# Twice nine units with split rows, and another order of banks and fillers at the start of attention

## The edit

- Units 19 to 27 of both passes become split units, with the low part by GpSimd.
- The first two query sets of the first sequence are turned into banks 1 and 2 instead of the common one. The fillers behind each of them and behind the keys (3, 3 and 6) become six behind the second query set.
- Of the four copies of the first keys, VectorE takes two, under a semaphore of its own.
- Of the statistics that VectorE measures, the tiles 12 to 15 move from before the first rotation to behind the low part of the queries.
- Behind each of the first 22 blocks of scores (`m < NM`) stand as many fillers as the block has matmuls: 32 in all.
- At the start of the second pass there are four fillers instead of ten.

```diff
-WHOLE = (*range(SEG), *range(ROUTE, LIST + 1), *range(UNITS - SEG, UNITS))
+WHOLE = (*range(SEG), *range(ROUTE + 9, LIST + 1), *range(UNITS - SEG, UNITS))
 SPLIT = [n for n in range(UNITS) if n not in WHOLE]
-LOW_POOL = [n for n in SPLIT if n < ROUTE]
+LOW_POOL = [n for n in SPLIT if n < ROUTE + 9]
...
                         if f == 1:
-                            stay_awake(3, sg_s[0][:, 0:512], 10)
+                            stay_awake(3, sg_s[0][:, 0:512], 4)
...
                         def turn_q(b, i):
                             act.wait_ge(A["q_turned"], SETS * b + i + 1)
-                            act.copy(qt[b % 3][:, i, :], ps[:, BM, :]).then_inc(A["q_kept"], 1)
+                            bank = 1 + i if b == 0 and i < 2 else BM
+                            act.copy(qt[b % 3][:, i, :], ps[:, bank, :]).then_inc(A["q_kept"], 1)
...
-                            for g in range(NKV):
+                            for g in range(NKV if b > 0 else NKV // 2):
                                 last = act.copy(kt[b % 3][grp(g), g, :], ps[grp(g), BM, :])
...
-                        measure(range(2 * TPB, 4 * TPB))
+                        measure(range(2 * TPB, 3 * TPB))
...
                             if b == 0:
-                                measure(range(4 * TPB, TILES))
+                                dve.wait_ge(A["k_turned"], 1)
+                                dve.wait_ge(A["keys_zeroed"], 1)
+                                for g in range(NKV // 2, NKV):
+                                    last = dve.tensor_copy(kt[0][grp(g), g, :], ps[grp(g), BM, :])
+                                last.then_inc(A["k_half_kept"], 1)
+                                measure(range(3 * TPB, TILES))
...
                         def turn_q(b, i):
-                            odd_job(A["q_kept"], SETS * b + i + 1)
+                            bank = BM
+                            if b == 0 and i < 2:
+                                bank = 1 + i
+                            else:
+                                odd_job(A["q_kept"], SETS * b + i + 1)
...
-                            if b == 0 and i < 2:
-                                stay_awake(3)
+                            if b == 0 and i == 1:
+                                stay_awake(6)
...
                             mm.then_inc(A["k_turned"], 1)
-                            if b == 0:
-                                stay_awake(6)
...
                             if m % NM == 0:
                                 pe.wait_ge(A["q_kept"], SETS * b + 2 * half + 2)
                                 pe.wait_ge(A["k_kept"], b + 1)
+                                if m == 0:
+                                    pe.wait_ge(A["k_half_kept"], 1)
...
                             mm.then_inc(A["m_made"], 1)
+                            if m < NM:
+                                stay_awake(w)
```

More of the change, by code:

```diff
@@ L193, in build @@
             "ms_made", "logs_made", "roots_made", "rs_made", "rotated", "q_high", "q_low", "kn_made", "v_made",
-            "q_turned", "q_kept", "k_turned", "k_kept",
+            "q_turned", "q_kept", "k_turned", "k_kept", "k_half_kept",
             "m_made", "m_reduced", "m_turned", "m_kept", "m_placed", "s_made", "exp_made", "masked", "o_made", "o_kept",
@@ L1596, in turn_q @@
                             for t in range(TPB):
-                                mm = pe.transpose(ps[:, BM, t * P:(t + 1) * P],
+                                mm = pe.transpose(ps[:, bank, t * P:(t + 1) * P],
                                                   qn[:, t, NKV * i:NKV * (i + 1), :].bitcast(F32).rearrange("p g c -> p (g c)"), ident)
                             mm.then_inc(A["q_turned"], 1)
-                            if b == 0 and i < 2:
-                                stay_awake(3)
+                            if b == 0 and i == 1:
+                                stay_awake(6)
                         def turn_k(b):
```

## What the kernel has to compute

```python
x = x + 0.5 * _L0_ffn_ref(_layernorm(x, axis=-1), ...)
x = x + _L0_attn_ref(_layernorm(x, axis=-1), ...)
x = x + 0.5 * _L0_ffn_ref(_layernorm(x, axis=-1), ...)

# _L0_ffn_ref: 8 experts, top 2 of them for a row, and a shared part
gate = jax.nn.silu(jnp.einsum('ech,ehi->eci', xg, rg))
up = jnp.einsum('ech,ehi->eci', xg, ru)
eout = jnp.einsum('eci,eih->ech', gate * up, rd)
shared = jax.nn.silu(x @ sg) * (x @ su) @ sd
return shared + SCALE * routed.reshape(b, s, h)

# _L0_attn_ref: 16 heads of 8, 4 key heads, ternary weights, 8 sequences of 512
scores = jnp.einsum('bqhd,bkhd->bhqk', q, kr) * scale
scores = jnp.where(causal[None, None], scores, jnp.asarray(-jnp.inf, scores.dtype))
probs = jax.nn.softmax(scores, axis=-1)
y = jnp.einsum('bhqk,bkhd->bqhd', probs, vr).reshape(bsz, seqlen, dim)
return ternary_linear(rms_norm(y), w_proj)
```

## Baseline

| | |
|---|---|
| median of the runs | 968.91 us |
| profiled execution: own time, span | 970.15 us, 968.4 us |
| TensorE busy, share of the span | 908.3 us, 94% |
| VectorE busy | 683.5 us, 71% |
| ScalarE busy | 568.3 us, 59% |
| GpSimd busy | 434.2 us, 45% |
| granted clock of TensorE, mean | 0.989 |

### Its profile

One profiled execution on the slowest core, in us unless ns is written; L12 is line 12 of the kernel. 1 busy time (PEld: TensorE's weight loads), 2 busy tenths in 40 slices (PEclk: granted clock), 3 DMA queues, 4 the chain that ended last, 5 costly groups with the idle time before them and its releaser, 6 DMA issues. The chain is left out here.

```text
span 968.4 us, 16256 instructions
## 1 busy us (share of the span) xinstructions
PE 908.3 (94%) x5497; PEld 669.1 (69%) x5497; DVE 683.5 (71%) x1993; ACT 568.3 (59%) x957; POOL 434.2 (45%) x541
## 2 busy tenths in 40 slices
PE   4999999999997899999999999999799999999998
PEld 3666679999865565666565666655467766999985
DVE  6658968777688777777777777785244576777767
ACT  3666236666535568677767777755456423666652
POOL 2543027674415446464646464524233202777440
PEclk9999999999999799999999999999999999999999
DMA  9878302553060000000000000000042400255309
GB/s 300 258 253 313 91 24 80 187 189 122 28 173 1 2 1 2 3 2 2 2 2 2 2 2 2 2 2 2 20 167 86 121 6 12 71 189 192 129 28 260
DMA packets 83730, 80.64 MB, mean 83 GB/s; under 512 B 14400, under 2 KB 69440, under 8 KB 83648
## 3 DMA queue, kind: packets, MB, share of 16 engines
q1 hardware_dynamic: 74752, 55.08, 18.7%
q0 software_dynamic: 7424, 23.41, 7.3%
q10 hardware_dynamic: 1472, 1.12, 0.4%
HBM read 46.55 MB, written 32.77 MB: 82 GB/s over the span
## 5 line engine op out<-in xcount | busy, mean ns | idle before, releaser
L1520 DVE CUSTOM_DVE_ANT_0 a_unread<-ps,a_causal 128x128 bf16<-128x128 f32 (+3 forms) x512 | 232.2, 488 | 83.0 <-PE ps L1624 80.2
L533 ACT ACTIVATE silu<-ps 128x512 f32<-128x512 f32 (+1 forms) x256 | 132.4, 517 | 233.6 <-PE ps L1037 233.3
L845 DVE TENSOR_TENSOR h<-ps,silu 128x512 f32<-128x512 f32 (+1 forms) x256 | 151.1, 590 | 139.9 <-ACT silu L533 135.0
L1462 ACT ACTIVATE a_pm<-ps 128x1024 f32<-128x1024 f32 x160 | 163.5, 1026 | 58.8 <-PE ps L1643 57.3
L1624 PE MATMUL ps<-a_kt,a_qt 128*128 128x128 f32 (+3 forms) x512 | 159.4, 374 | 8.9 <-DVE a_negm L1520 6.2
L1624 PEld LDWEIGHTS ps<-a_kt,a_qt 128*128 128x128 f32 x512 | 85.3, 194 | 85.0 <-DVE a_negm L1520 56.7
L448 POOL DMA_INDIRECT first<-xn_rows,gidx x80 | 83.1, 1038 | 115.0 <-DVE gidx L803 91.2
L1387 POOL TENSOR_SCALAR_AFFINE_SELECT a_pm<-a_pm 128x512 f32<-128x512 f32 (+1 forms) x160 | 88.1, 563 | 94.2 <-ACT a_pm L1462 94.2
L1643 PE MATMUL ps<-a_qt,a_kt 128*128 128x128 f32 (+3 forms) x512 | 113.9, 334 | 3.2 <-DMA a_qt<-a_nmt 3.2
L461 POOL DMA_INDIRECT routed_rows<-second,sidx x80 | 79.8, 998 | 66.9 <-DVE second L867 45.6
L1657 PE MATMUL ps<-a_pm,a_v 128*32 128x512 f32 (+3 forms) x1024 | 94.8, 444 | 0.0
(11 more groups left out here) (258 smaller groups left out, 1752.7 us busy)
## 6 DMA issues: line engine op xcount, KB each, us to landing
routed_rows<-zero SPq DMA_DIRECT2D x16, 512.0 KB, 6.1
whi<-expert_parts SPq DMA_DIRECT2D x14, 512.0 KB
wlo<-expert_parts SPq DMA_DIRECT2D x14, 512.0 KB
expert_parts<-whi POOLq DMA_DIRECT2D x8, 768.0 KB, 4.5
expert_parts<-wlo POOLq DMA_DIRECT2D x8, 768.0 KB, 6.8
first<-routed_rows SPq DMA_DIRECT2D x20, 256.0 KB, 5.1
xn_rows<-xn SPq DMA_DIRECT2D x16, 256.0 KB, 3.5
whi<-expert_parts SPq DMA_DIRECT2D x14, 256.0 KB
```

Source lines behind the costliest of these rows:

```text
L533: act.activation(s_[:, n % 2, 0:width(n)], ps[:, 2 * (n % 2), 0:width(n)], ACT.Silu).then_inc(S["silu_made"], 1)
L845: dve.tensor_tensor(h_[:, n % SPLITS, 0:w], ps[:, 2 * (n % 2) + 1, 0:w], s_[:, n % 2, 0:w], ALU.mult)\
L1462: act.activation(pm[q % 2][:, c, :], ps[:, bank:bank + 2, :].rearrange("p b c -> p (b c)"), ACT.Exp, scale=SC).then_inc(A["exp_made"], 1)
L1520: last = dve.tensor_tensor_reduce(out=unread[:, m % 2, part], in0=ps[:, BX + m % 2, part], in1=causal[:, SEQ - keys:SEQ], scale=-1.0, scal ...
```

## A guess before measuring

The prediction took TensorE to set the pace in the changed feed-forward stretch, and VectorE to be the next limit at attention's start; 0.7 + 0.9 + 1.4 + 1.5 = 4.5 us off 968.9 gave 964.4 us, range 961 to 968.

## Timing with the edit

The kernel now needs 0.94% more time.

The kernel became slower: 980.34 us, the median of five runs (976.58 to 980.86), against 968.91 us. The ratio is 1.0094 with a 95% interval of 1.007 to 1.0118, so 7 to 11 us were lost where 4.5 us of gain had been forecast. The ratios in this document are estimated from the single runs of both kernels and are not the quotients of the medians, which here differ from them by 0.1 to 0.3%.

The account below looks back on a forecast made before the run.

Parts of the forecast that it names:

- TensorE bounds the nine units: Feed-forward passes, units 19 to 27: TensorE sets the pace, busy 23.37 of 23.90 us, with VectorE busy 20.84 us.
- a split unit saves it 0.15 us: Units 19 to 27: 2.10 us per split unit against 2.25 whole, so nine save 1.35 us a pass.
- The forecast of 0.7 and 0.9 us won: Gain kept of 1.35 us a pass from splitting units 19 to 27: 0.7 us first pass, 0.9 us second.
- the first pass's term: First feed-forward pass, units 19 to 27 split: 0.7 us won, lowered from 1.35 for weight splits and delayed weight stores.
- the new high cast behind the exponential: Second pass, unit 19: the cast queues behind ScalarE's exponential, so 0.9 us is kept of 1.35.
- weight stores wait behind low parts: First pass: GpSimd's weight stores now wait behind low parts, one of two reasons to keep 0.7 us of 1.35.
- four fillers instead of ten give 1.4 us: Start of the second pass: fillers end near 699.2 us and no longer hold back the transposes, 1.4 us saved.
- The danger named with it: Second pass's start: six fillers fewer let the clock fall to half, some 6 us lost, 970.4 us in all.
- attention's start gives 1.5 us: Start of attention, separate banks and moved fillers: 2.3 us back, less 0.8 us for fillers delaying TensorE.
- The later stretch: Attention, 321 to 333 us, clock 0.50 before: fillers behind the maxima should hold the clock.

## Review

### Why the prediction was wrong

**The main cause.** Units 19 to 27 of each feed-forward pass lie under the routing, where VectorE works through short operations between the products h that TensorE waits for. The change put a GpSimd subtraction of 1.29 us into each of these units. A VectorE operation that reads two tiles of SBUF and starts inside it is held until the subtraction is over: one with 256 columns took 1.49 us where it had taken 0.42. In the first pass this happened to L710, L711 (twice), L747, L753, L760, L766 and L769, 6.9 us more by their durations. VectorE went from 20.84 of 23.90 us busy to 27.26 of 28.60, and TensorE, which had set the pace, waited up to 2.33 us at a time for h (0.53 before).

Behind that longest wait its granted clock was 0.54 from 97.6 to 101.3 us, the lower level for most of the stretch, which cost about 1.5 us more. The nine units with their surroundings took 5.03 us more in the first pass and 2.72 in the second, where no wait was over 1.32 us and the clock stayed at 1.00.

With these units alone changed the kernel took 980.15 us (ratio 1.0101 to the kernel before, which took 971.63 us beside these runs); with them alone undone 969.97 us (0.9995). With three memsets, 1.50 us together, in place of each of GpSimd's subtractions of 1.29, it took 970.25 us (1.0003), with the VectorE operations named above back at their old durations. That last run shows the cause, for the queues, casts and waits were all still there.

The slow clock came with the waits. Under the nine units of the first pass it was also at 0.50 for some 3 us in the kernel with these units alone changed (longest wait 2.34 us) and in the one with the low parts on VectorE (1.87 us). It stayed at 1.00 there with the memsets (1.01 us) and in the kernel before (0.53 us). That the wait brings it on was not tried by itself.

The Trainium skill states this rule: by "SBUF — State Buffer", section "Who interferes with whom", a VectorE instruction with two SBUF inputs contends with a GpSimd instruction that reads SBUF, and not with one that only writes it. By the same section of the Trainium skill the ports that the two engines share are an exclusive lock, and the order of issue decides which of the two is blocked. The traces here agree: 1.49 us against the subtraction, 0.42 against the memsets.

**Point by point.**

- That TensorE bounds the nine units and a split unit saves it 0.15 us. The price of a unit was right (2.10 us against 2.26 from unit to unit, before and after), and TensorE was the bound before. The step that failed is the next one: the sum counted only TensorE's time and put what GpSimd's new low parts do to VectorE at nothing, without a reason; all it said of them was that weight stores wait behind them. With 20.84 of 23.90 us, VectorE had 3.1 us to spare in the first pass, and the subtractions cost it 6.9. The forecast of 0.7 and 0.9 us won became 5.03 and 2.72 lost. Freed of the collision, by the kernel with the memsets, the split units win 0.28 us (25.92 to 25.64) and 0.73 us (25.10 to 24.37). So the first pass's term was too high even then: VectorE is close behind TensorE there, and the longest wait for h grew from 0.53 to 1.01 us.
- That the new high cast behind the exponential costs a little in the second pass. It does: the first split unit came 2.36 us behind the unit before it in the changed kernel's second pass, and 2.52 us with the memsets, instead of 2.10. So this was of the right kind and size. That weight stores wait behind low parts was not tried by itself.
- That four fillers instead of ten give 1.4 us at the start of the second pass. The transposes start 1.00 us after the fillers instead of 2.39: 1.39 us won. The danger named with it, a clock at half for some 12 us there, did not come true: the clock was 1.00 from 705 to 720 us.
- That attention's start gives 1.5 us. It gave nothing that could be measured. Attention's part and the fillers together, without the units, came to a ratio of 0.9995 (0.9974 to 1.0015), that is 0.5 us won, plus or minus 2. Less the 1.39 us of the fillers, attention is at a loss of about 0.9 us, with the same uncertainty, against 1.5 us of gain forecast. Single traces say much the same: attention took 408.94 and 410.69 us in two kernels with its old start, and 410.42 to 412.27 us in four with the new one. The mechanism was read rightly in its first half: the first block of scores started 13.17 us after the first pass's last fillers instead of 16.21, but VectorE had its key copies (1.40 us) and 20 measurements (3.96 us) first, and its first reduction began 17.46 us after those fillers instead of 16.87 (16.93 in the kernel with the units undone). What was missed is what TensorE does meanwhile: it stood idle for 3.85 us, after which its clock was 0.50, the lower level, from 313 to 316 us. The later stretch did keep its clock (0.93 instead of 0.50 over 12 us), but the one slow stretch was exchanged for a shorter one. Whether this or the 32 fillers ate the rest was not tried, so the cause of this missing 1.5 us stays open.

The trace of before already had the sign. L741 reads two SBUF tiles of 256 columns like L710, and took 0.62 us instead of 0.42, because it began at 80.44 us, inside a subtraction of GpSimd that ran from 79.48 to 80.77. Ahead of it L739, of the same width but with one input from PSUM, met the same subtraction at 79.53 and took 0.41.

### What to carry to other kernels

Before work is moved to GpSimd, look at what VectorE does at that moment: an operation there with two inputs in SBUF waits for the end of a GpSimd operation that reads SBUF, and the price is VectorE's, here up to 1.07 us for each subtraction of 1.29. Where VectorE is nearly full, the same subtraction on VectorE itself (0.60 us each, 975.54 us in all) was cheaper than on GpSimd (980.34 us), and leaving the units whole was best (969.97 us). Where an operation in the trace of the kernel before takes longer than others of its kind and shape (0.62 us instead of 0.42 here), it is worth the question what ran beside it. And a wait can cost more than its length: behind the 2.33 us that TensorE waited, a stretch at the lower clock cost about 1.5 us more.

### What the runs showed of the hardware

- The exclusion works both ways. At attention's start, GpSimd's L1370 took 0.99 us in the changed kernel, where it had started at 303.87, just behind VectorE's subtraction L1506 (303.85, 0.69 us). In the kernel before VectorE's (L1505 there) came later, at 299.31, a hundredth behind GpSimd's, which took 0.46 us, and VectorE's took 0.99. Whoever came second was held. After, then before:

```profile
303.85 0.69 DVE L1506 TENSOR_TENSOR a_qn<-a_rot,a_qn 128x512 fp32r<-128x512 f32 x1 [0.69 <-ACT a_qn L1438]
303.87 0.99 POOL L1370 TENSOR_TENSOR a_kn<-a_rot,a_kn 128x128 fp32r<-128x128 f32 x1
```

```profile
299.31 0.99 DVE L1505 TENSOR_TENSOR a_qn<-a_rot,a_qn 128x512 fp32r<-128x512 f32 x1 [0.69 <-ACT a_qn L1438]
299.30 0.46 POOL L1370 TENSOR_TENSOR a_kn<-a_rot,a_kn 128x128 fp32r<-128x128 f32 x1
```

- A cast on GpSimd, which reads one tile of SBUF, collides too: begun at 302.53 us, inside VectorE's L1289 (302.34, 0.82 us), it took 0.79 us instead of 0.29. Memsets on GpSimd do not: L1278 took its 0.82 us beside them.
- A VectorE operation with one SBUF input is not held: L709, a reduction, took 0.41 us at 86.15, beside the subtraction that began at 86.10.
- A held VectorE operation of 256 columns ended 0.27 to 0.29 us after GpSimd's end (L711: 94.89 to 95.18), and one of 512 columns 0.54 to 0.55 us after it (L769: 109.99 to 110.53).
- VectorE's reductions with an input from PSUM kept their durations beside a 1.30 us GpSimd operation with two SBUF inputs (L1520 at 0.28 us each beside L1276 at 323.16, before).
- A whole float32 unit and a split unit differ by only 0.16 us on TensorE (2.26 and 2.10 us from start to start), so the split form has little to pay other engines with.
